# Residual rows in buffers of their own, loaded behind the inputs on SP's queue

### What is the reference?

```python
# x: (128 graphs, 64 nodes, 512), adj: (64, 64), weights 512 x 512
z_l = x @ W_lang.T;  z_g = x @ W_grav.T;  v = x @ W_V.T
zn  = z_l / max(norm(z_l), EPS)
A_l = max(zn @ zn.T, 0) * not_eye                       # cosines
d2  = max(sq + sq.T - 2 * z_g @ z_g.T, 0)               # sq: squared norms of z_g
A_g = exp(-d2 / (2 * sigma**2)) * not_eye
K   = w_l * row_stochastic(A_l * adj) + (1 - w_l) * row_stochastic(A_g * adj)
out = layernorm(x + (K @ v) @ W_O.T)
```

### Which lines change?

Each group's residual rows get a buffer of their own. SP issues both loads right behind the last input load, with no wait; ScalarE's `load_rows` is gone. To make room, the rounded parts of C are written over those of W_O (`w_hi[OUT]`, `w_lo[OUT]`), which `c_jobs` has read by then.

```diff
@@ buffers
         w_two = sb("w_two", [P, DC, 2, 2, HALF])
-        rows = [w_two[:, 2:4, :, :, :].rearrange("p c h w e -> p (c h) (w e)"), stage[1]]
+        rows = [sb(f"rows{i}", [P, TILES, D]) for i in range(GROUPS)]
...
-        c_hi, c_lo = sb("c_hi", [P, DC, D], F32R), sb("c_lo", [P, DC, D], F32R)
+        c_hi, c_lo = w_hi[OUT], w_lo[OUT]
@@ SP, behind the loads of the inputs
             sp.dma_start(scal[:, 1:2], log_sigma.partition_broadcast(P)).then_inc(small_loaded, 16)
+            for g in range(GROUPS):
+                sp.dma_start(rows[g][:, :, :], x_rows[g].rearrange("t p d -> p t d")).then_inc(rows_loaded[g], 16)
+
@@ ScalarE
-            def load_rows():
-
-                for m in (1, 2, 3, 4):
-                    act.wait_ge(s_lo_ready[m], 2)
-                act.dma_start(rows[0], x_rows[0].rearrange("t p d -> p t d")).then_inc(rows_loaded[0], 16)
-                act.wait_ge(h_lo_ready[1], DC)
-                act.wait_ge(t_sum_ready[1], 2)
-                act.wait_ge(t_sum_ready[3], 2)
-                act.dma_start(rows[1][:, :, :], x_rows[1].rearrange("t p d -> p t d")).then_inc(rows_loaded[1], 16)
...
             s_part(4, LANG)
-            load_rows()
             z12(0)
```

### What did one profiled run look like?

One profiled execution on the slowest core, in us unless ns is written; L12 is line 12 of the kernel. 1 busy time (PEld: TensorE's weight loads), 2 busy tenths in 40 slices (PEclk: granted clock), 3 DMA queues, 4 the chain that ended last, 5 costly groups with the idle time before them and its releaser, 6 DMA issues.

```text
span 110.6 us, 2210 instructions; the slowest of 8 cores (107.4 to 110.6 us)
## 1 busy us (share of the span) xinstructions
PE 93.8 (85%) x646; PEld 74.7 (68%) x646; DVE 66.8 (60%) x143; ACT 54.7 (49%) x106; POOL 19.3 (17%) x42
## 2 busy tenths in 40 slices
PE   6998999999999999999999999994029976959900
PEld 6985668888888888898887988882017752706700
DVE  1445897999999998979650020077020378887160
ACT  2623998775999998100024208500029240276740
POOL 3000020003930000011800000007100000738420
PEclk9999999999999999999999999999965699999995
DMA  1989999980000000001489820200020402122663
GB/s 46 226 219 263 358 293 324 333 247 2 0 0 0 0 6 0 0 6 38 79 210 213 176 101 20 36 0 1 13 37 0 142 1 51 44 98 96 256 213 105
DMA packets 8508, 11.76 MB, mean 106 GB/s; under 512 B 2224, under 2 KB 3504, under 8 KB 8496
## 3 DMA queue, kind: packets, MB, share of 16 engines
q1 hardware_dynamic: 7008, 9.13, 29.1%
q10 hardware_dynamic: 1488, 2.49, 8.9%
HBM read 9.50 MB, written 2.11 MB: 105 GB/s over the span
## 4 chain that ended last, share of the span: by engine, by line
DMA 35%; PE 31%; DVE 10%; issue 8%; SPq 4%; ACT 4%; POOL 3%; DVEq 1%; POOLq 1%; ACTq 0%
DMA cols_dram<-cols 14%; PE ring L428 11%; DMA cols_dram<-norm 9%; PE gram L428 7%; DMA spread<-cols_dram 6%; DMA w_two<-w_pairs 6%; PE aux L428 4%; PE spare_bank L428 4%; SPq L301 3%; DVE zT L995 2%; POOL rstd L382 2%; PE gram L564 1%; PE ring L564 1%; DVE att_T L1087 1%; PE spare_bank L577 1%
## 5 line engine op out<-in xcount | busy, mean ns | idle before, releaser
L564 PE MATMUL ring<-c_hi,hT_hi 128*128 128x512 f32 (+1 forms) x20 | 8.7, 434 | 6.5 <-DVE dist L1034 6.5
L731 ACT ACTIVATE expd<-dist,exp_bias,scal 128x64 f32<-128x64 f32 x8 | 2.9, 429 | 15.7 <-DVE dist L1034 15.7
L564 PEld LDWEIGHTS ring<-c_hi,hT_hi 128*128 128x128 f32 x20 | 4.3, 215 | 8.5 <-issue 7.7
L382 POOL TENSOR_TENSOR rstd<-moments,minus_half 128x1 f32<-128x1 f32 (+1 forms) x7 | 5.0, 720 | 20.7 <-DVE moments L1109 20.5
L564 PE MATMUL ring<-c_lo,hT_hi 128*128 128x512 f32 (+1 forms) x20 | 8.3, 417 | 0.0
L564 PE MATMUL ring<-c_hi,hT_lo 128*128 128x512 f32 (+1 forms) x20 | 8.3, 416 | 0.0
L1042 DVE TENSOR_TENSOR att<-lang,spread 128x256 f32<-128x256 f32 x2 | 1.2, 623 | 11.6 <-DMA spread<-cols_dram 11.6
L428 PE MATMUL ring<-hT_hi,w_hi 128*128 128x512 f32 x20 | 7.8, 398 | 0.1
L428 PE MATMUL ring<-hT_lo,w_hi 128*128 128x512 f32 x20 | 7.6, 390 | 0.0
L428 PE MATMUL ring<-hT_hi,w_lo 128*128 128x512 f32 x20 | 7.6, 390 | 0.0
L366 POOL TENSOR_TENSOR exp_bias<-norm,exponent_scale 128x4 f32<-128x4 f32 x2 | 0.9, 452 | 37.0 <-DVE norm L1029 37.0
(11 more groups left out here) (198 smaller groups left out, 253.3 us busy)
## 6 DMA issues: line engine op xcount, KB each, us to landing
stage<-xT SPq DMA_DIRECT2D x7, 256.0 KB, 8.6
zT<-w_v SPq DMA_DIRECT2D x4, 256.0 KB, 8.6
zT<-wT_o SPq DMA_DIRECT2D x4, 256.0 KB, 9.0
w_two<-w_pairs SPq DMA_DIRECT2D x2, 512.0 KB, 11.2
w_two<-x ACTq DMA_DIRECT2D x1, 1024.0 KB, 10.5
stage<-x ACTq DMA_DIRECT2D x1, 1024.0 KB, 16.1
out<-w_two SPq DMA_DIRECT2D x4, 256.0 KB, 2.1
w_two<-w_pairs SPq DMA_DIRECT2D x3, 256.0 KB, 7.6
```

Source lines behind the costliest of these rows:

```text
L382: pool.tensor_tensor(rstd[:, i:i + n], moments[:, i:i + n, 1], minus_half[:, 0:n], ALU.pow).then_inc(rstd_ready, n)
L564: last = pe.matmul(bank(name), a[g][:, c, tile], b[:, c, cols_], start=(c == 0 and n == 0), stop=(c == DC - 1 and n == 2))
L731: act.activation(expd[:, t, :], dist[:, t, :], ACT.Exp, bias=exp_bias[g][:, t:t + 1], scale=scal[:, 7:8]).then_inc(exp_ready, 1)
```

### How long did it take before?

| what | before |
|---|---|
| median of 3 runs | 111.2 us (109.72 to 111.28) |
| the profiled execution | 112.14 us, span 110.6 us on its slowest core |
| busy share of the span | PE 85%, DVE 60%, ACT 49%, POOL 17% |
| share of the chain that ended last | DMA 35%, PE 31%, DVE 10%, issue 8% |
| DMA of which, in that chain | cosine vector to DRAM 14%, norm vector to DRAM 9%, spreads 6% |
| 50 to 60 us | PE busy 10.00 of 10 us, DVE 5.82, DMA share 0.60, 132 GB/s |
| 60 to 66 us | PE busy 6.00 of 6 us, DVE 0.61, DMA share 0.70, 155 GB/s |
| 66 to 72 us | PE busy 6.00 of 6 us, DVE 0.00, DMA share 0.13, 26 GB/s |
| 78 to 84 us | PE busy 1.64 of 6 us, DVE 0.60, granted clock 0.74 |
| 84 to 90 us | PE busy 6.00 of 6 us, granted clock 0.69 |

### What happened to the run time?

New time over old: 0.930, so faster.

The changed kernel takes 102.75 us (median of 4 runs, 102.29 to 103.42), the kernel before beside it 110.69 us (4 runs, 109.72 to 111.28): a ratio of 0.930, 95% interval 0.920 to 0.940. Some executions, mostly with two or four cores at a granted clock near 0.82, took longer than the rest; times and ratios leave these out, and of the two kernels with on-chip copies, whose profiled executions (112.26 and 112.29 us) were of this kind, only the cores at the higher clock are read.

A forecast was written before the change was run, and what follows sets the result against it. The prediction took the chain of small norm exchanges through DRAM, held up by the late row loads, as the bound, with TensorE barely not. Sum: 111.2 - 8.9 = 102.3 us, range 100.5 to 105.0 us.

The forecast's parts named there:

- Where the first group's store waits: First group's cosine store beside the two row loads: 11.33 us against 4.63 us undisturbed, difference put down to the loads.
- The step from transfer times to the chain: First group's store and spread shorten by 8.3 us, issue up to 1 us earlier; chain moves 8.3 to 9.3 us.
- The chain behind it keeps its lengths: After the first group's language product, second group's norms follow at once; all moves forward 8.3 to 9.3 us.
- TensorE barely not the bound: Second group's value jobs on TensorE start at 76, end near 81.5 us; attention factors near 83 us; hardly any gain lost.
- The early loads cost nothing: Row loads at the input loads' tail take 7 us, until about 31 us, behind everything the products wait for.
- The base: Time of the kernel before, 111.2 us, from which the forecast takes 8.9 us to reach 102.3 us.
- The rival: First group's stores slow for another reason, such as other cores' traffic; nothing moves, 111 us; 0.04 for within 2%.

### Why was the prediction right?

It gave 102.3 us in a range of 100.5 to 105.0 us, faster with 0.95; measured were 102.75 us against 110.69 us before.

**The cause.** The main cause of the gain is that the two 1 MB reads of the residual rows no longer run between 50 and 67 us, while the first group's norms go through DRAM and back. With the new buffers and only the loads put back to their old place and time the kernel took 109.2 us, as long as the kernel before (ratio 1.001, 0.996 to 1.007). With the early loads kept and the same 2 MB read once more at the old time, into memory nobody reads, it took 108.0 and 108.7 us. The traffic makes nearly all of the difference, not the buffers and not the early arrival.

**Where the first group's store waits.** The prediction put its length down to the row loads and did not say how they hold it. The packets of the traces show it. Before, the 2 KB store of the cosine vector was issued at 55.98 us, its packets moved from 62.92 to 64.99 us, at the tail of the row loads (last packet 65.08 us), and it landed at 67.31 us. After, it was issued at 53.77 us, its packets moved from 54.84 to 56.89 us, and it landed at 59.48 us. From the last packet to the landing it is 2.3 us before and 2.6 us after. So all of the 5.6 us lie in the wait before its packets moved, behind bulk packets that were issued ahead of it on the same core.

**The step from transfer times to the chain.** The prediction took the second group's store and spread (4.63 and 2.58 us) as the undisturbed lengths of the first group's (11.33 and 4.23 us), gave 8.3 us for the two, and up to 1 us for an earlier issue. The trace after has 5.71 and 2.91 us, so 6.9 us, and the issue came 2.2 us earlier (53.77 instead of 55.98 us). The parts were mis-sized by 1.4 and 1.2 us in opposite directions; their sum, 9.15 us at the first group's language product (72.26 to 63.11 us), is within the 8.3 to 9.3 us that were given, and that it fits so well is in part luck. The first group's store is 1.1 us longer than the second's also without row loads: the reading of one as the other's undisturbed length was too generous. One reading was wrong: store and spread were both said to run exactly in the time of the row loads. The spread began at 67.87 us, when both loads had landed (the later one at 67.4 us). Its 1.6 us were put down to the loads without an overlap; on the mean of the eight cores the time from the spread's issue to the product fell only from 4.17 to 3.65 us.

**The chain behind it keeps its lengths.** It was said that the second group's norms could follow the first group's product at once and that all later steps move forward alike. From the first group's language product to the second's it was 15.19 us before and 14.89 us after; from the first group's attention weights to the end 19.1 and 18.8 us. Right.

**TensorE barely not the bound.** It was said that the second group's value jobs would start near 76 and end near 81.5 us, with the attention weights at about 83 us. They start at 75.83 us without the wait of 6.48 us that stood before them, and end at 81.43 us; the matmuls of the attention weights start at 82.81 us after a wait of 1.38 us. Right for the slowest core. On three of the eight cores these matmuls start without a wait, so there TensorE is already the bound; in another execution of the changed kernel the chain of the slowest core ran through TensorE up to 81.0 us. The clock between 78 and 90 us went from 0.74 and 0.69 to 1.00; before, it had fallen while TensorE stood idle ahead of those jobs. In the kernel before, the slow jobs ended at 90.6 us and the attention weights came only at 91.9 us, so that clock had cost nothing by itself.

**The early loads cost nothing.** It was said that they only lengthen the tail of the loading, to about 31 us. They prolong it from about 24 to about 32 us. The first norm store was issued at 49.38 us instead of 49.28 us: TensorE kept its pace through all of it. Right.

**The base.** The sum took its 8.9 us off a median of 111.2 us. The kernel before then took 110.69 us and the gain was 7.9 us: the base was 0.5 us too high and the gain 1.0 us too large, and the two errors partly cancel in the time. The spans of the two profiled executions differ by 9.8 us, as the profiled execution of the kernel before took 112.14 us, more than any of its timed runs. On another chip the gain was 6.2 us. How much the late loads cost thus varies from execution to execution and chip to chip, and one trace (9.8 us) overstates it here.

**The rival.** The prediction's other side was that the stores are slow for another reason, such as other cores' traffic, and that nothing moves. This is ruled out: the long store comes and goes with the late loads. Other cores can still play a part, as all eight read at the same time: 2 MB from DRAM took 10.9 to 13.5 us from the first packet to the last in the kernel before, the same 2 MB copied from SBUF to SBUF 6.2 to 6.9 us. Whether the reads are that slow because eight cores read at once, no run tells apart.

The on-chip copy in rows of 2 KB held the store until its own last packet as well (4.7 us from the store's issue to its last packet, 2.8 us without traffic and 9.1 us with the row loads, means of the cores); it was only done sooner. With the copy in rows of 512 bytes the engines were busy at 0.77 to 1.22 and the store took 5.62 us, but half of that copy was issued behind it. So a high busy share alone does not hold the store. The times of the packets point to what is issued ahead of it and how long that needs; no run issued the store ahead of the same loads to test it.

The Trainium skill, "DMA: Bandwidth & Descriptors", section "Latency and other measured facts", says that access to device memory takes longer under high load, and that a lighter load makes a transfer's fixed cost smaller. The store does not show it here: from its last packet to its landing it is 2.3 us beside the row loads and 2.6 us without them. The same page, section "Issuing engines are not separate DMA queues", says that transfers from all issuing engines interleave on the same 16 DMA engines. The trace agrees that the two queues share the engines: the store, on SP's queue, moved its packets among the last of the row loads on ScalarE's queue.

### What carries over to other kernels?

A transfer of a few bytes on the critical chain should not be issued behind bulk transfers of the same core, even if these are on another queue and nobody waits for them; compare the same small transfer in a stretch with and without bulk traffic, look at when its packets move, and issue the bulk where only bulk is under way. When a control experiment replaces one traffic by another, keep not only the bytes but also what is issued ahead of the transfer in question, and how long it runs. Memory for early loads can often be found in operands whose last reader has ended. Before adding up such a gain, look at more than one core and execution: contention costs vary, while the order of the chain does not.

### What did the runs show of the hardware that was not expected?

- The packets of a 2 KB store on SP's queue moved between 6.9 and 9.0 us after its issue, at the tail of 2 MB of reads that had been issued ahead of it on ScalarE's queue; without them they moved between 1.1 and 3.1 us after it. Its way from the last packet to the landing was not longer beside the reads (2.3 and 2.6 us).
- With half of an on-chip copy of 2 MB issued behind the store, the store did not wait for that half: 1335 to 1878 of the copy's 4096 packets were still to come when its last packet moved (six cores).
- One late load of 1 MB instead of two gave the store about half of its delay (7.9 us on the mean of the cores, 10.6 with both, 4.5 with none), but brought back 6.5 of the 8.0 us at the product behind it.
- The same 2 MB read for the second time landed after 7.9 and 11.0 us, for the first time after 10.5 and 16.1 us, from the same queue into the same places, on another chip; on one chip the middle of the two loads was 9.4 to 10.8 us against 11.0 to 12.6 us.
- A 2 KB store to DRAM took 5.62 us while an on-chip copy held the core's DMA engines at 0.77 to 1.22, and 11.33 us while reads from DRAM held them at 0.57 to 1.09.
